# Lots of four edge tiles in a ring, and one sum for each (lot, block) step

## The chip, the cores and the metric

The kernel runs on one core of one Trainium2 chip. The core has five engines that run side by side: TensorE (PE, matrix products into PSUM), VectorE (DVE), ScalarE (ACT), GpSimd (POOL, which here mostly issues gathers) and SyncE (SP, which issues plain DMAs). The metric is the device time of one launch in microseconds. A change of this kernel's time by 1% is about what the runs can tell.

## The reference, cut to what matters

One layer of a graph network on 6250 nodes of 256 features and 100,000 edges. What the change touches is the graph attention with its segment sums:

```python
h = (x @ W).reshape(N, HEADS, F_HEAD)               # 8 heads of 32
a_src = jnp.einsum('nhf,hf->nh', h, att_src)
a_dst = jnp.einsum('nhf,hf->nh', h, att_dst)
e = jax.nn.leaky_relu(a_src[src] + a_dst[dst], NEG_SLOPE)
e_exp = jnp.exp(e - e_max[dst])
denom = jax.ops.segment_sum(e_exp, dst, num_segments=N)
out = jax.ops.segment_sum(e_exp / denom[dst] * h[src], dst, num_segments=N)
```

Beside it stand a linear attention over all nodes (`q`, `k` through `elu + 1`, `kv = k^T v`, `q kv` over a normalizer) and, after both are added, a mixture of experts with two of eight chosen for all tokens, a GELU between two products, and a layer norm. The edges come sorted by destination, and the destination is `6250 * uniform ** 2`, so low nodes have many edges and high ones few.

## The kernel before, in words

Nodes are cut into 49 blocks of 128 and edges into 784 tiles of 128. Three stages follow one another.

*Setup.* The nodes are normalized, turned on TensorE and projected (`project`, L881), and rows of 264 numbers (256 features and eight source terms) go to a table in HBM. From the last destination of each edge tile the kernel works out a list of 832 steps: each is a pair (edge tile, node block), and from one step to the next either the tile or the block moves on by one. GpSimd then gathers for each step the 128 destinations and the 128 sources of its tile (L551, `row_gathers`), and TensorE turns them (`turn_rows`, L906), so that step k has its destinations in column k of `dl` and its sources in column k of `srci`.

*Edges.* The loop runs in bodies of 16 steps, four quads of four. For a step, GpSimd gathers 128 rows of the table (L596). ScalarE makes one-hot matrices of the destinations, in one direction for the sum (`oh`, L707 and L717) and in the other for spreading (`oht`, L714 and L720). TensorE multiplies `oht` with the destination terms of the block (`spread_ad`, L966, f32, 16 columns), VectorE adds source and destination terms, applies the leaky slope and subtracts (L1333, L1336, L1339), ScalarE takes the exponential (`p_of`, L725 to L728), VectorE weighs the four gathered tiles in place (`weigh`, L1311), and TensorE multiplies each tile with its one-hot matrix (`sum_up`, L976), every tile of a quad into a bank of its own. VectorE adds each of the four banks to its block in `acc` (L1321). Source indices are copied for each quad by ScalarE (`stage`, L733). At the head of a body VectorE and TensorE load the 16 block addresses into registers (`blocks_of`, L362).

*Hooks.* Into bodies 1 to 25 the keys and values of the linear attention are hooked (`kv_h0`, `kv_h1`, `kv_h2`), at body 25 their sums are folded (`m_stage`), and in bodies 26 to 51 the queries are worked off (`att_h0` to `att_h4`): VectorE does L1376, L1382, L1383, L1389 and L1395 there. All engines run their lists in the order written; semaphores tie them together. A gather into a slot waits until its quad was summed (`summed`).

*After the edges* the sums are divided, added and normalized, and the experts run (L1155, L1165).

## Time and profile before

| | us |
|---|---|
| median of 3 runs (1576.74 to 1588.39) | 1579.24 |
| the profiled execution itself | 1574.23 |
| its span, first to last instruction | 1572.4 |
| TensorE busy | 1414.5 (90%) |
| VectorE busy | 977.1 (62%) |
| ScalarE busy | 998.8 (64%) |
| GpSimd busy | 977.8 (62%) |
| mean granted clock of TensorE | 0.904 of full |

The busy times are means over three stages that have different limits, and a busy TensorE is not one at its peak, since its products are pipelined and their ends are modelled. "Idle before" is the time an engine stood before a group of instructions, and the arrow names what released it; "issue" means that it waited for nothing the profile shows. The granted clock is 1.00 at 2.4 GHz and 0.50 at 1.2 GHz; values between are means over a stretch.

### The profile page before, as it was taken

What the parts mean: (1) busy time and instruction counts of PE and PEld (TensorE: products, weight loads), DVE (VectorE), ACT (ScalarE), POOL (GpSimd) and SP (SyncE); (2) the same over time, 40 slices, a digit from 0 to 9 for tenths busy, and PEclk for the clock granted to TensorE, in tenths of its full rate; (3) what the DMA queues carried; (4) which work ended last, traced back from release to release, by engine and by line L of the source; (5) the groups of instructions that cost most, each with busy time, mean ns of one, the idle gap of its engine ahead of it and who ended that gap; (6) DMA issues with size and microseconds to landing.
All of it is one profiled execution on the core that took longest, in us unless ns stands there. A gap on an engine that the chain in (4) does not pass through costs nothing.

```text
span 1572.4 us, 29242 instructions
## 1 busy us (share of the span) xinstructions
PE 1414.5 (90%) x6481; PEld 1082.3 (69%) x6482; DVE 977.1 (62%) x2574; ACT 998.8 (64%) x2754; POOL 977.8 (62%) x1095
## 2 busy tenths in 40 slices
PE   8868898989889998888999999999967999999998
PEld 6646776777777776677877777777733567566665
DVE  7546766667666766677768677677788424333242
ACT  3677877778777877688778778778737221211211
POOL 4757777777777777677777777777757323323231
PEclk9978999889898988899789789788889999999999
DMA  9845555555555555455555555555510200000000
GB/s 273 292 136 142 150 147 145 146 146 149 147 146 147 149 144 143 110 147 149 141 143 150 135 145 147 141 144 146 141 39 1 71 17 20 20 17 23 13 23 19
DMA packets 118173, 184.93 MB, mean 118 GB/s; under 512 B 23034, under 2 KB 91262, under 8 KB 118110
## 3 DMA queue, kind: packets, MB, share of 16 engines
q0 software_dynamic: 40384, 113.43, 27.7%
q1 hardware_dynamic: 47806, 43.86, 8.9%
q10 hardware_dynamic: 29952, 27.28, 7.5%
q8 instruction: 13, 0.21, 0.1%
q14 instruction: 18, 0.15, 0.0%
HBM read 164.81 MB, written 20.48 MB: 118 GB/s over the span
## 4 chain that ended last, share of the span: by engine, by line
PE 69%; DMA 11%; DVE 10%; issue 5%; POOL 4%; DVEq 1%; ACT 0%; SPq 0%; POOLq 0%
PE bank L976 23%; PE bank L1155 11%; PE bank L1165 11%; DMA work<-table,idx 10%; PE bank L966 8%; PE bank L997 4%; PE bank L1062 4%; DVE acc L1321 3%; PE bank L1034 3%; PE bank L987 2%; POOL work L596 1%; PE bank L1002 1%; DVE work L1458 1%; POOL work L551 1%; DVE acc L1451 1%
## 5 line engine op out<-in xcount | busy, mean ns | idle before, releaser
L596 POOL DMA_INDIRECT work<-table,idx x832 | 786.4, 945 | 279.0 <-issue 267.2
L976 PE MATMUL bank<-work 128*128 128x264 f32 x1664 | 499.5, 448 | 102.7 <-DVE acc L1321 97.3
L976 PEld LDWEIGHTS bank<-work 128*128 128x128 f32 x1664 | 311.4, 209 | 234.7 <-issue 109.8
L1321 DVE TENSOR_TENSOR acc<-acc,bank 128x264 f32 x832 | 356.9, 429 | 42.1 <-PE bank L976 0.9
L707 ACT ACTIVATE work<-iota_f,dl 128x128 f32<-128x128 f32 x832 | 263.4, 389 | 1.1 <-issue 1.1
L966 PEld LDWEIGHTS bank<-aa,work 128*128 128x128 f32 x1664 | 249.4, 215 | 20.9 <-issue 2.1
L1311 DVE TENSOR_TENSOR work<-work,bank 128x1024 f32<-128x1024 f32 x208 | 251.0, 1207 | 2.3 <-ACT bank L727 2.3
L855 ACT ACTIVATE work<-bank,work 128x512 f32<-128x512 f32 (+1 forms) x104 | 68.8, 661 | 268.4 <-PE bank L1155 268.0
L966 PE MATMUL bank<-aa,work 128*128 x1664 | 225.8, 269 | 0.8 <-ACT work L720 0.8
L1333 DVE TENSOR_TENSOR work<-work,bank 128x32 f32<-128x32 f32 x208 | 38.9, 187 | 231.0 <-PE bank L966 136.7
L725 ACT ACTIVATE work<-work 128x32 f32<-128x32 f32 x208 | 47.3, 227 | 212.0 <-DVE work L1339 211.6
L1155 PE MATMUL bank<-xT,work 128*128 (+1 forms) x416 | 172.0, 572 | 0.7 <-DVE work L1528 0.7
L1165 PE MATMUL bank<-work 128*128 128x256 f32 (+1 forms) x784 | 171.9, 378 | 0.0
L1165 PEld LDWEIGHTS bank<-work 128*128 128x128 f32 (+1 forms) x784 | 147.8, 189 | 26.9 <-issue 5.7
L714 ACT ACTIVATE work<-work,place 128x512 f32<-128x512 bf16 x208 | 149.2, 717 | 0.0
L717 ACT ACTIVATE work<-work,ones 128x512 f32<-128x512 f32 x208 | 147.0, 707 | 0.7 <-PEq L951 0.7
L720 ACT ACTIVATE work<-work,ones 128x512 f32<-128x512 f32 x208 | 146.9, 706 | 0.0
L640 POOL TENSOR_TENSOR work<-work,half 128x1 f32<-128x1 f32 x49 | 35.3, 721 | 172.9 <-DVE work L1556 169.2
L1155 PEld LDWEIGHTS bank<-xT,work 128*128 128x128 f32 x416 | 77.2, 192 | 88.4 <-issue 87.7
L1549 DVE TENSOR_TENSOR work<-bank,work 128x256 f32<-128x256 f32 x49 | 20.8, 425 | 163.7 <-PE bank L1165 163.2
L634 POOL TENSOR_TENSOR work<-work 128x256 f32<-128x256 f32 x49 | 35.7, 729 | 78.9 <-DVE work L1541 78.9
L1062 PE MATMUL bank<-m_sb,work 128*128 128x256 f32 x196 | 66.7, 479 | 0.0
(215 smaller groups left out, 1544.9 us busy)
## 6 DMA issues: line engine op xcount, KB each, us to landing
work<-dst_rows ACTq DMA_DIRECT2D x208, 128.0 KB, 3.4
work<-table,idx POOLq DMA_INDIRECT x832, 3.0
table<-work SPq DMA_DIRECT2D x12, 528.0 KB, 5.7
xn_d<-acc SPq DMA_DIRECT2D x6, 1024.0 KB, 7.4
work<-xn_d SPq DMA_DIRECT2D x24, 256.0 KB, 3.3
work<-in_x_dram SPq DMA_DIRECT2D x24, 256.0 KB
out_dram<-work SPq DMA_DIRECT2D x48, 128.0 KB, 1.7
acc<-in_x_dram SPq DMA_DIRECT2D x4, 1024.0 KB, 12.1
```

What stands on the lines that cost most here:

```text
L596: pool.indirect_dma_start(out=gath[:, j, :], out_offset=None, in_=table[:, :], in_offset=bass.IndirectOffsetOnAxis(ap=idx[:, j:j + 1], axi ...
L707: last = act.activation(away[1][:, t, :], iota_f[:], ACT.Abs, bias=dl[:, bass.ds(QUAD * q + t, 1)], scale=-1.0)
L714: act.activation(away[0], dlr[:, QUAD * (j % 4):QUAD * (j % 4) + QUAD, :], ACT.Abs, bias=place[:], scale=-1.0).then_inc(dlr_used, 1)
L717: act.activation(oh[j % 4], away[1], ACT.Relu, bias=ones[:, 0:1], scale=-1.0).then_inc(oh_made, 1)
L720: act.activation(oht[j % 2], away[0], ACT.Relu, bias=ones[:, 0:1], scale=-1.0).then_inc(oht_made, 1)
L966: last = pe.matmul(bank[2 if j % 2 == 0 else 7][:, o:o + 16], oht[j % 2][:, t, :], aa[:, 8:][:, bass.ds(b[t], 16)], start=True, stop=True)
L976: last = pe.matmul(bank[SUMS[t]][:, 0:ROW], oh[j % 4][:, t, :], gath[:, 4 * (j % 4) + t, :], start=True, stop=True)
L1062: last = pe.matmul(o, qn[:, m * 2 * P + t * P:m * 2 * P + t * P + P], m_sb[:, m, :], start=False, stop=(m == C - 1))
L1155: last = pe.matmul(bank[k % 4][:, 0:n], w1s[:, e, c, j * P:j * P + P], xTv[:, c, bass.ds(4 * P * g, n)], start=(c == 0), stop=(c == C - 1))
L1165: last = pe.matmul(bank[4 + t][0:min(P, n - t * P), 0:D], hT[:, k, t * P:min(t * P + P, n)], w2s[:, k, :], start=(k == 0), stop=(k == EJ - 1))
L1311: dve.tensor_mul(h, h, p_bank(j).unsqueeze(3).broadcast_to([P, QUAD, HEADS, FH])).then_inc(weighed, 1)
L1321: dve.tensor_add(sums, sums, bank[SUMS[t]][:, 0:ROW]).then_inc(added[t], 1)
```

## The change

Edge tiles are put into lots of four (512 edges). The list of steps is now made of pairs (lot, block), 196 + 48 = 244 steps, where it had 832 (tile, block) steps. A lot that spans several blocks is gathered once and used in several steps.

- GpSimd gathers 196 lots, four gathers each, into a ring of four lots (`gathers`, L645), and waits for `lot_free` before it writes a slot again.
- SyncE waits in order for each lot's landing and counts it in `arrived`, and waits for the last step of a lot to be weighed before it counts `lot_free` (`lots`). It copies the source indices by DMA, for 16 tiles at a time, instead of ScalarE for four. For this it loads four counts into registers once for each four lots.
- The weighing goes to a buffer of its own (`wgt`, two), since a lot may be weighed for more than one block.
- TensorE sums the four tiles of a step in one PSUM bank (`start` at the first, `stop` at the last), so VectorE adds once for each step, not four times.
- The destination terms are kept as three bf16 parts; `spread_ad` multiplies them with a bf16 one-hot (48 columns), and VectorE adds the three parts in `whole_ad` (L1409).
- VectorE makes the one-hot for spreading (`one_hot_of_dst`, L1404, bf16); ScalarE no longer does.
- A body is four steps of what were quads; there are 61. At its head VectorE loads four block addresses, four lot addresses and four counts (`blocks_of`, `lots_of`, `counts_of`).
- The hooks of the queries stand in three bodies of four; the input for the hooks is fetched by ScalarE's queue, which was SyncE's. The key sums come out of the key and value product by a column of ones.
- In the setup the source rows are read straight from the input, cast on GpSimd and turned on TensorE (`turn_srcs`); only the destinations are gathered, eight of them, and turned after the projection.

The head of VectorE's first loop, before:

```order
L1415 UNCONDITIONAL_BRANCH
L1415 ISA
L362 TENSOR_LOAD brow_acc
L1330 REGISTER_ALU
L1331 ISA [waits gathered10,gathered11,gathered9,gathered8]
L1333 TENSOR_TENSOR work<-work,bank2 128x32 [waits ad_made]
L1321 ISA [waits added3,summed]
```

The same place now, as far as the loads go (`L381`, `L391` and `L387` load registers):

```order
L1518 ISA
L381 TENSOR_LOAD brow_acc
L391 ISA
L391 TENSOR_LOAD lot_at
L387 REGISTER_ALU
L387 TENSOR_LOAD lot_in
L387 ISA x3
L387 TENSOR_LOAD lot_in
L387 ISA x3
L387 TENSOR_LOAD lot_in
L387 ISA x3
L387 TENSOR_LOAD lot_in
```

One register load became six, and each of the four single ones is followed by its bounds tests and the next address.

A step of VectorE in that loop, before (a quad: four adds between the operations of the score):

```order
L1333 TENSOR_TENSOR work<-work,bank2 128x32 [waits gathered3,gathered2,ad_made,gathered1,gathered0]
L1321 ISA [waits added3,summed]
L1321 TENSOR_TENSOR acc<-acc,bank0 128x264
L1336 SCALAR_TENSOR_TENSOR work<-work 128x32 [waits et_made]
L1321 ISA [waits added0]
L1321 TENSOR_TENSOR acc<-acc,bank1 128x264
L1339 TENSOR_TENSOR work<-bank2,work 128x32 [waits el_made]
L1321 ISA [waits added1]
L1321 TENSOR_TENSOR acc<-acc,bank3 128x264
L1321 ISA [waits added2]
L1321 TENSOR_TENSOR acc<-acc,bank4 128x264
L1311 TENSOR_TENSOR work<-work,bank2 128x4x256 [waits p_made]
```

and now (one add, then the score of two steps ahead, the sum of the bf16 parts, the one-hot, the weighing):

```order
L1432 ISA [waits added,summed]
L1432 TENSOR_TENSOR acc<-acc,bank0 128x264
L1414 ISA [waits ads_made,arrived]
L1414 TENSOR_TENSOR work<-work,bank2 128x32
L1416 SCALAR_TENSOR_TENSOR work<-work 128x32 [waits et_made]
L1418 TENSOR_TENSOR work<-bank2,work 128x32 [waits el_made]
L1409 TENSOR_REDUCE bank7<-bank4 128x64 [waits ad_made]
L1401 ISA
L1404 TENSOR_SCALAR work<-work,place 128x512 [waits ad_made,dlr_in1]
L1425 ISA [waits summed,p_made]
L1425 TENSOR_TENSOR work<-work,bank2 128x4x256
```

Three adds went; `TENSOR_REDUCE` and `TENSOR_SCALAR` over 128x512 came in, and the operations of the score follow one another with nothing between them.

The core of the diff:

```diff
-STEPS = ET + NT - 1
-BODIES = STEPS // BODY
-SC = -(-STEPS // P)
+NB = NT - 1
+NQ = ET // QUAD
+WHOLE = EDGES // (QUAD * P)
+STEPS = NQ + NB
+BODIES = STEPS // 4
+KW = 256
+SC = KW * QUAD // P
 SW = SC * P
-WHOLE = EDGES // P
-NB = NT - 1
+SRC = -(-ET // P)
+SLOTS = 4
+LOT = QUAD * ROW
+NG16 = ET // BODY
 CH = 112
 CL = EP // CH
-SUMS = (0, 1, 3, 4)
-AD_AT = 448
-P_AT = AD_AT - QUAD * HEADS
+SUMS = (0, 1)
+ADS_AT = 0
+P_AT = ADS_AT + QUAD * 16
+KV = (6, 3)
...
+        def counts_of(eng, counts, k, n, most):
+
+            return [eng.value_load(counts[0:1, bass.ds(k + t, 1)], min_val=1, max_val=most) for t in range(n)]
+
+        def lots_of(engine, k, n):
+
+            return nc.values_load_multi_w_load_instructions(
+                lot_at[0:1, bass.ds(k, n)], engines=[engine], min_val=0, max_val=(SLOTS - 1) * LOT,
+                skip_runtime_bounds_check_because="one of SLOTS lots")[1]
...
+            def stage(g, h):
+                sp.dma_start(idx[:, BODY * h:BODY * h + BODY], srci[:, bass.ds(BODY * g, BODY)]).then_inc(idx_in[h], 16)
+
+            def lots(g, h, more=True):
+                last = counts_of(sp, lot_out, 4 * g - 4, 4, STEPS)
+                for j in range(4):
+                    sp.wait_ge(weighed, last[j])
+                    sp.sem_inc(lot_free, 1)
+                    sp.wait_ge(got[(j + 2) % 4], QUAD * 16 * g + (QUAD * 16 if j >= 2 else 0))
+                    sp.sem_inc(arrived, 1)
+                    if j == 1 and more:
+                        stage(g + 1, 1 - h)
+
+            sp.wait_ge(src_padded, 32)
+            sp.wait_ge(srci_made, 1)
+            stage(0, 0)
+            stage(1, 1)
+            for j in range(2):
+                sp.wait_ge(got[j], QUAD * 16)
+                sp.sem_inc(arrived, 1)
+            with sp.Fori(0, NG16 // 2 - 1) as u:
+                lots(2 * u + 1, 1)
+                lots(2 * u + 2, 0)
...
+            def gathers(g, h, lots=range(4)):
+                for j in lots:
+                    pool.wait_ge(idx_in[h], 16 * (g // 2) + 16 if isinstance(g, int) else 16 * g[1] + 16)
+                    if g != 0:
+                        pool.wait_ge(lot_free, 4 * (g if isinstance(g, int) else g[0]) + j - 3)
+                    settle(pool)
+                    for t in range(QUAD):
+                        pool.indirect_dma_start(out=gath[:, QUAD * j + t, :], out_offset=None, in_=table[:, :],
+                                                in_offset=bass.IndirectOffsetOnAxis(ap=idx[:, BODY * h + QUAD * j + t:BODY * h + QUAD * j + t + 1], axis=0)).then_inc(got[j], 16)
...
-            def one_hots(q, j, u):
-
-                act.wait_ge(dlr_in[j % 4], 16 * u + 16)
-                act.wait_ge(oht_made, q + 1)
-                act.activation(away[0], dlr[:, QUAD * (j % 4):QUAD * (j % 4) + QUAD, :], ACT.Abs, bias=place[:], scale=-1.0).then_inc(dlr_used, 1)
+            def one_hots(q, j):
+
                 act.wait_ge(away_made, q + 1)
-                act.wait_ge(summed, q + 1)
+                if after(q, 4):
+                    act.wait_ge(summed, q - 3)
                 act.activation(oh[j % 4], away[1], ACT.Relu, bias=ones[:, 0:1], scale=-1.0).then_inc(oh_made, 1)
-                act.wait_ge(dlr_used, q + 1 + 4)
-                act.wait_ge(ad_made, q + 1)
-                act.activation(oht[j % 2], away[0], ACT.Relu, bias=ones[:, 0:1], scale=-1.0).then_inc(oht_made, 1)
 
             def p_of(q, j):
                 act.wait_ge(eu_made, q + 1)
-                act.wait_ge(den_put, q + 1)
+                if after(q, 1):
+                    act.wait_ge(den_put, q)
                 act.activation(ev, eu[j % 2], ACT.Relu).then_inc(eu_pos, 1)
                 act.wait_ge(eu_pos, q + 1)
                 act.activation(p_bank(j), ev, ACT.Exp, scale=-1.0).then_inc(p_made, 1)
-                act.activation(gath[:, 4 * (j % 4):4 * (j % 4) + 4, D:ROW], ev, ACT.Exp, scale=-1.0).then_inc(den_put, 1)
-
-            def stage(q, j):
-
-                o = QUAD * (j % 4)
-                act.copy(idx[:, o:o + QUAD], srci[:, bass.ds(QUAD * q + BODY, QUAD)]).then_inc(idx_staged, 1)
+                if after(q, 2):
+                    act.wait_ge(summed, q - 1)
+                act.activation(wgt[j % 2][:, :, D:ROW], ev, ACT.Exp, scale=-1.0).then_inc(den_put, 1)
...
+                pe.wait_ge(oht_made, q + 1)
+                if after(q, 1):
+                    pe.wait_ge(ads_made, q)
                 for t in range(QUAD):
-                    o = AD_AT + 16 * t
-                    last = pe.matmul(bank[2 if j % 2 == 0 else 7][:, o:o + 16], oht[j % 2][:, t, :], aa[:, 8:][:, bass.ds(b[t], 16)], start=True, stop=True)
+                    last = pe.matmul(bank[4][:, 48 * t:48 * t + 48], oht[j % 2][:, t, :], parts[:, bass.ds(b, 48)], start=True, stop=True)
                 last.then_inc(ad_made, 1)
 
             def sum_up(q, j):
-                pe.wait_ge(oh_made, q + 1 + 1)
-                pe.wait_ge(den_put, q + 1 + 1)
+                pe.wait_ge(oh_made, q + 1)
+                pe.wait_ge(den_put, q + 1)
                 pe.wait_ge(weighed, q + 1)
+                if after(q, 2):
+                    pe.wait_ge(added, q - 1)
                 for t in range(QUAD):
-
-                    pe.wait_ge(added[t], q + 4 if t < QUAD - 1 else q + 5)
-                    last = pe.matmul(bank[SUMS[t]][:, 0:ROW], oh[j % 4][:, t, :], gath[:, 4 * (j % 4) + t, :], start=True, stop=True)
+                    last = pe.matmul(bank[SUMS[j % 2]][:, 0:ROW], oh[j % 4][:, t, :], wgt[j % 2][:, t, :], start=(t == 0), stop=(t == QUAD - 1))
                 last.then_inc(summed, 1)
...
-            def weigh(q, j):
-                dve.wait_ge(p_made, q + 1 + 2)
-                g = gath[:, 4 * (j % 4):4 * (j % 4) + 4, :]
-                h = g[:, :, 0:D].rearrange("p t (k f) -> p t k f", f=FH)
-                dve.tensor_mul(h, h, p_bank(j).unsqueeze(3).broadcast_to([P, QUAD, HEADS, FH])).then_inc(weighed, 1)
-
-            def score_and_add(score_q, js, u, add_q, b, adds_first=False):
-
-                def add(t):
-                    if add_q is not None:
-                        sums = acc[:, bass.ds(b[t], ROW)]
-                        if t == 0:
-                            dve.wait_ge(summed, add_q + 1 + 4)
-                        dve.wait_ge(added[t - 1], add_q + 5)
-                        dve.tensor_add(sums, sums, bank[SUMS[t]][:, 0:ROW]).then_inc(added[t], 1)
-
-                if score_q is None or adds_first:
-                    for t in range(QUAD):
-                        add(t)
-                    add_q = None
-                if score_q is None:
-                    return
-                for t in range(QUAD):
-                    dve.wait_ge(got[4 * (js % 4) + t], 16 * u + 16)
-                dve.wait_ge(ad_made, score_q + 1 + 2)
-                ad = bank[2 if js % 2 == 0 else 7][:, AD_AT:AD_AT + 16 * QUAD].rearrange("p (t k) -> p t k", t=QUAD)
-                dve.tensor_add(et, gath[:, 4 * (js % 4):4 * (js % 4) + 4, D:ROW], ad[:, :, 0:8]).then_inc(et_made, 1)
-                add(0)
-                dve.wait_ge(et_made, score_q + 1 + 2)
+            def lot(at):
+                return work[:, bass.ds(at, LOT)].rearrange("p (t f) -> p t f", f=ROW)
+
+            def one_hot_of_dst(q, j, u):
+                dve.wait_ge(dlr_in[j % 4], 16 * u + 16)
+                if after(q, 2):
+                    dve.wait_ge(ad_made, q - 1)
+                dve.tensor_scalar(oht[j % 2], dlr[:, QUAD * (j % 4):QUAD * (j % 4) + QUAD, :], place[:], None, ALU.is_equal).then_inc(oht_made, 1)
+
+            def whole_ad(q, j):
+                dve.wait_ge(ad_made, q + 1)
+                of = bank[4][:, 0:QUAD * 48].rearrange("p (t s k) -> p t k s", t=QUAD, s=3)
+                dve.tensor_reduce(ads_bank(j), of, AX_X, ALU.add).then_inc(ads_made, 1)
+
+            def score(q, j, at, lots_in):
+                dve.wait_ge(arrived, lots_in)
+                dve.wait_ge(ads_made, q + 1)
+                dve.tensor_add(et, lot(at)[:, :, D:ROW], ads_bank(j)[:, :, 0:8]).then_inc(et_made, 1)
+                dve.wait_ge(et_made, q + 1)
                 dve.scalar_tensor_tensor(out=el, in0=et, scalar=SLOPE, in1=et, op0=ALU.mult, op1=ALU.max).then_inc(el_made, 1)
-                add(1)
-                dve.wait_ge(el_made, score_q + 1 + 2)
-                dve.tensor_sub(eu[js % 2], ad[:, :, 8:16], el).then_inc(eu_made, 1)
-                add(2)
-                add(3)
+                dve.wait_ge(el_made, q + 1)
+                dve.tensor_sub(eu[j % 2], ads_bank(j)[:, :, 8:16], el).then_inc(eu_made, 1)
+
+            def weigh(q, j, at):
+                dve.wait_ge(p_made, q + 1)
+                if after(q, 2):
+                    dve.wait_ge(summed, q - 1)
+                h, w = (t[:, :, 0:D].rearrange("p t (k f) -> p t k f", f=FH) for t in (lot(at), wgt[j % 2]))
+                dve.tensor_mul(w, h, p_bank(j).unsqueeze(3).broadcast_to([P, QUAD, HEADS, FH])).then_inc(weighed, 1)
+
+            def add(q, j, b):
+                dve.wait_ge(summed, q + 1)
+                if after(q, 1):
+                    dve.wait_ge(added, q)
+                sums = acc[:, bass.ds(b, ROW)]
+                dve.tensor_add(sums, sums, bank[SUMS[j % 2]][:, 0:ROW]).then_inc(added, 1)
...
+            def body(i, hooks):
+                b = blocks_of(mybir.EngineType.DVE, brow_acc, ROW, 4 * i, 4)
+                if there(4 * i + 2):
+                    n = 4 if there(4 * i + 5) else 2
+                    at, lots_in = lots_of(mybir.EngineType.DVE, 4 * i + 2, n), counts_of(dve, lot_in, 4 * i + 2, n, NQ)
                 for j in range(4):
                     q = 4 * i + j
-                    more = not (last and j >= 2)
-                    score_and_add(q + 2 if more else None, j + 2, i + (j + 2) // 4, q, b[QUAD * j:QUAD * j + QUAD], last)
+                    add(q, j, b[j])
+                    if there(q + 2):
+                        score(q + 2, j + 2, at[j], lots_in[j])
+                    if there(q + 3):
+                        whole_ad(q + 3, j + 3)
+                    if there(q + 5):
+                        one_hot_of_dst(q + 5, j + 1, i + (j + 5) // 4)
                     if j in hooks:
                         hooks[j]()
-                    if more:
-                        weigh(q + 2, j + 2)
+                    if there(q + 2):
+                        weigh(q + 2, j + 2, at[j])
```

## Rows read from the trace of the kernel before

**Rows 1.** Busy time of each engine by stage (us, instructions), granted clock, DMA share, GB/s.

```profile
90.46:1162.90 1072.44, 961.97 (x4730) 780.31 (x4730) 747.50 (x1854) 845.84 (x2486) 786.40 (x832) 0.87 0.55 142
...
1162.90:1572.40 409.50, 380.66 (x1406) 244.33 (x1406) 173.57 (x527) 108.02 (x183) 146.17 (x175) 0.97 0.07 22
```

**Rows 2.** The page's groups: count, busy us, mean ns, idle before, releaser.

```profile
L596 POOL DMA_INDIRECT work<-table,idx x832 | 786.4, 945 | 279.0 <-issue 267.2
```

**Rows 3.** Timeline (start us, length us, line, operation), GpSimd, first and last gather.

```profile
90.46 0.97 POOL L596 DMA_INDIRECT work<-table,idx  x1 [4.51 <-DMA table<-work]
...
1150.44 0.95 POOL L596 DMA_INDIRECT work<-table,idx  x1 [0.30 <-issue]
```

**Rows 4.** Timeline, VectorE, a body with attention.

```profile
1050.39 0.43 DVE L1321 TENSOR_TENSOR acc<-acc,bank 128x264 f32 x1
...
1050.73 0.18 DVE L1336 SCALAR_TENSOR_TENSOR work<-work 128x32 f32<-128x32 f32 x1
...
1058.20 1.21 DVE L1311 TENSOR_TENSOR work<-work,bank 128x1024 f32<-128x1024 f32 x1
...
1059.33 0.18 DVE L1333 TENSOR_TENSOR work<-work,bank 128x32 f32<-128x32 f32 x1
...
1061.45 0.17 DVE L1382 TENSOR_SCALAR work<-bank 128x16 f32<-128x16 f32 x1
...
1061.82 1.16 DVE L1311 TENSOR_TENSOR work<-work,bank 128x1024 f32<-128x1024 f32 x1
...
1068.41 0.69 DVE L1395 TENSOR_TENSOR xT<-bank,work 128x512 f32 x1 [1.40 <-PE bank L1062]
...
1069.02 1.21 DVE L1311 TENSOR_TENSOR work<-work,bank 128x1024 f32<-128x1024 f32 x1
...
1070.76 0.19 DVE L1333 TENSOR_TENSOR work<-work,bank 128x32 f32<-128x32 f32 x1 [0.53 <-PE bank L966]
```

**Rows 5.** Timeline, VectorE, the first score, with no adds between.

```profile
99.15 0.19 DVE L1333 TENSOR_TENSOR work<-work,bank 128x32 f32<-128x32 f32 x1 [5.41 <-DMA work<-table,idx]
...
99.38 0.19 DVE L1336 SCALAR_TENSOR_TENSOR work<-work 128x32 f32<-128x32 f32 x1
```

**Rows 6.** Groups of VectorE by line, then the timeline of VectorE and GpSimd in the setup.

```profile
L1273 DVE TENSOR_REDUCE work<-aa 128x8 f32<-128x392 f32 x1 | 1.1, 1114 | 2.3 <-POOL aa L547 2.3
...
L1259 DVE TENSOR_SCALAR work<-work 128x128 f32<-128x128 int32 x7 | 1.5, 282 | 0.0
...
L1217 DVE TENSOR_REDUCE work<-work 48x1 f32<-48x781 f32 x1 | 1.0, 958 | 0.0
...
58.20 2.76 DVE L1202 TENSOR_SCALAR acc<-acc,work 128x256 f32<-128x256 f32 x8 [2.85 <-POOL work L516]
...
49.09 3.62 POOL L551 DMA_INDIRECT work<-dst_pad,work  x1 [0.18 <-issue]
...
59.89 0.94 POOL L551 DMA_INDIRECT work<-dst_pad,work  x1 [0.30 <-issue]
```

**Rows 7.** Timeline, places with a register load: VectorE after the flag, SyncE's expert loads.

```profile
92.57 0.57 DVE L1291 TENSOR_TENSOR work<-work,aa 128x392 f32<-128x392 f32 x1 [1.19 <-issue]
...
1221.10 1.55 SPq L469 DMA_DIRECT2D work<-in_L_ffn_W_dram  x2
...
1222.83 0.37 SPq L472 DMA_DIRECT2D work<-in_L_ffn_b_dram  x1
```

**Rows 8.** Timeline, TensorE, at the full clock and at half.

```profile
1104.36 1.94 PE L976 MATMUL bank<-work 128*128 128x264 f32 x8
...
1106.14 0.96 PE L966 MATMUL bank<-aa,work 128*128 x8
...
1106.95 1.97 PE L1034 MATMUL bank<-xT,wqs 128*128 x8
...
1119.86 3.87 PE L976 MATMUL bank<-work 128*128 128x264 f32 x8
```

**Rows 9.** Timeline, TensorE, turning the gathered rows in the setup.

```profile
76.38 1.76 PE L906 MATMUL bank<-ident,work 128*128 128x128 f32 x7 [6.92 <-DVE work L1259]
```

## What was predicted

> **What bounds the kernel now.** I read the stages first. From 0 to 90 us the layer norm, the projection and the tables are made; from 90.46 to 1162.90 us the edge stage runs [rows 1], with linear attention hooked into it; after that the second half of the layer, 409.5 us, which the change does not touch. So only two places can move: the edge stage, and how early it starts.
>
> In the edge stage TensorE looks like the limit (962 of 1072 us busy), but its gaps are not what sets the pace. The gathers are: 832 of them, 945 ns each, and the idle time before them is "issue", which is GpSimd's own time and no wait [rows 2]. One starts about every 1.26 us (945 ns and some 0.31 us). 831 such steps are 1047 us; the first and the last start 1060 us apart [rows 3]. The missing 13 us are one pause, where the sums of the key and value half are folded. Every (tile, block) step needs a gather of its own, so four steps cost 5.04 us, and TensorE, VectorE and ScalarE fit their work under that.
>
> **The change, part by part.**
>
> *Gathers.* 196 lots of four tiles give 784 gathers for 832; at 5.04 us for a lot the gathers need 988 us in all, 60 less. But the work is now in 244 steps, each (lot, block), and a step does not always bring a lot. A step moves on either by a lot or by a block, and the reference squares a uniform number for the destination: block b ends after 100000 x sqrt((b+1) x 128/6250) edges. Block 0 takes 28 lots, block 11 ends near lot 97, and in the last third a block takes two lots and three steps. Step 104, where the attention work begins, stands at lot 93; the last 140 steps share about 101 lots, so there the gathers allow 14.4 us for a body of four steps, against 17.9 before (93 x 5.04/26 = 18.0 in the first 26 bodies). The question is whether some engine needs more than 14.4 us there.
>
> *VectorE, one step.* The order of instructions shows what it now issues. One add of 128x264 for four: 0.34 us from start to start (1050.39 to 1050.73) [rows 4]. Three dependent 128x32 operations without adds between them, 0.2 us and then 0.23 each [rows 5]: 0.64. The weighing, same size, out of place: 1.13 from start to the next start (1058.20 to 1059.33) [rows 4]. New: a reduction that sums 192 numbers in threes with a stride. The bounds are 781 numbers in a row in 0.96 us and 392 strided ones in 1.11 us [rows 6]: with some 0.15 us that any of them takes, 0.35 and 0.62; I take 0.45. New: the one-hot of the destinations on bf16, 128x512. Seven 128x128 tensor_scalars take 1.5 us, 0.21 each, and eight 256 wide ones 2.76, 0.345 each [rows 6]: 128 elements more cost 0.13, so 512 cost 0.61 if bf16 goes no faster than f32, and 0.21 if it costs only what the small one does; I take 0.30, as half the bytes per element should put it nearer the small row. Sum: 0.34 + 0.64 + 1.13 + 0.45 + 0.30 = 2.86 us, 11.4 for a body. Before it was about 3.4 a step, against 5.04.
>
> *VectorE, the head of a body.* Before: one register load. After: six (blocks, lot addresses, and four single counts, each with two or three sequencer instructions behind it). What a load costs: between the weighing and the next body VectorE is idle 0.53 us (before 1070.76) [rows 4] with one load and the branch. Two other places price a single one: the flag's load and its branch hold VectorE for 1.19 us, and on SyncE the second of the expert loads lies between issues that start 1.15 us apart where the next pair is 0.58 apart (the double row ends at 1222.65, so its second issue of 0.40 starts at 1222.25), so 0.58 [rows 7]. Six at 0.58 are 3.5; 1.13 may hide under the weighing: 2.3. If nothing hides, 3.5; by the flag's row 4.5 or more. I take 3.0. The ends are 0.5 (all six as cheap as the one is now) and 6.0 (6 x 1.19 less 1.13).
>
> *VectorE, the attention hooks*, unchanged: three passes of 128x512 at 0.61 from start to start (1068.41 to 1069.02), and two small ones, 0.37 together (1061.45 to 1061.82) [rows 4]: 2.2 us. A body with attention is 11.4 + 2.2 + 3.0 = 16.6 us; a bare one 14.4; one with the key and value work 15.0, below the gathers' 15 to 20 in the first 26 bodies, so those stay bound by the gathers.
>
> *TensorE.* The f32 product that spreads the destination terms goes from eight passes (0.81 us, 1106.14 to 1106.95) to four bf16 matmuls; I take 0.4 and bound it by 0.1 and 0.81. The four 264 wide products stay at 1.78 us at the full clock of 2.4 GHz (1104.36 to 1106.14) [rows 8]. From the stage's row: 962 us less 208 x (1.78 + 0.81)/0.87 = 619 leaves 343 for the hooks; after it is 244 x 2.18/0.87 = 611, and 343 less 25 x 0.8/0.87 for the key sums that go, together 931 us, still 87% of the stage. A body with attention takes 4 x 2.18/0.87 + 6.7 = 16.7 us of TensorE, as much as VectorE. Two chains this even do not overlap perfectly: VectorE already stands 1.40 us for TensorE once in such a body (before 1068.41) [rows 4]. I add 1.0 us: 17.6.
>
> *ScalarE* loses two of three 128x512 passes and the index copy for each step and issues two kinds of DMA more; it had 846 of 1072 us. Priced at nothing: VectorE's longer chain covers it.
>
> *SyncE* becomes the one that tells VectorE of a landing and GpSimd of a free slot. It waits for lot L weighed before it looks for lot L+2; that was weighed a step earlier. Its four loads, 4 x 0.58 = 2.3 us, stand once in four lots, below one step. The ring holds 20 us of gathers. I price it at nothing; if it came late, it would add its 2.3 us once in four lots, at most 110 us.
>
> *Setup.* The gathers of source rows go (seven of 1.25 us), and TensorE no longer turns rows in the middle of the projection, where it stood 6.92 us for them and came out at half clock [rows 9]. The table is stored sooner: 8.5 us (7 to 9.5). The three casts and two subtractions for the bf16 parts (some 3 us) fall before the first lot has landed.
>
> **The sum.** The first gather starts at 90.5 - 8.5 = 82. Body 26 starts when lots 0 to 94 have landed and the step in hand is done: 95 x 5.04 + 3 + 4 = 486, so 568. The pause: 581. Then 26 bodies of 17.6 and nine of 14.4: 587, so 1168, for 1162.9 before. The span goes from 1572.4 to 1577.5, the profiled execution's own 1574.2 to 1579.3. The median shown, 1579.2, is 0.3% above that execution; I say **1580 us**. What the gathers give in the first half (some 45 us with the setup) the register loads and the 36 extra steps take back in the second.
>
> **Rivals.**
> 1. *The gathers stay the bound throughout.* If loads hide (0.5 us), a body with attention is 15.1 and a bare one 11.9 by VectorE, and the ring evens them out to the gathers' 14.4: 101 x 5.04 + 6 = 515 for 587, so 72 us less: 1507. For it: 0.53 us is all that is seen at a body's head now. Against: the four single loads each feed a bounds test at once. Halfway, 1545. Chance 0.27.
> 2. *Slower, by the register loads on VectorE.* Place: the head of each of the 35 last bodies. At 6.0 us a head, bodies are 20.6 and 17.4: 692 for 587, 1685. It decides from 3.5 us on (17 us more, over 1%). Halfway, 1630. Chance 0.21.
> 3. *Slower, by TensorE's clock.* The stage has a granted clock of 0.87, so a quarter of it is spent at 1.2 GHz, where 264 wide products take 3.87 us for eight as the trace gives them and not 1.94 [rows 8]. Shorter work and an idle head may bring more of that. At 0.70, a body with attention needs (8.7 + 5.8)/0.70 = 20.7 us: 81 more, 1660. It decides below 14.5/17.6 = 0.82. Against: the first half has slack, and a late TensorE is then busy without a gap. Chance 0.10.
> 4. *Slower, by the one-hot holding up GpSimd.* If each held a gather for its 0.3 us where the gathers bind, 104 x 0.3 = 31 us: 1611. Against: a gather that lies wholly inside eight tensor_scalars on VectorE took 0.94 us, as all in the stage do. For it: the very first gather of the program took 3.62 us beside such a run, though a first one may have reasons of its own [rows 6]. Chance 0.06.
>
> To the fourth, from the row first: one gather in a run of tensor_scalars went at its usual 0.94 us. The Trainium skill ("SBUF — State Buffer", section "SBUF: two separate sides") says that while VectorE runs an operation in a two-port mode, GpSimd is locked out and cannot write descriptors for its DMAs. By that rule the time would be rival 4's 1611; by the 0.94 us the term is nothing, and the sum goes by that.
>
> That the change doesn't do what it says (a ring that never runs ahead) I give 0.01. The forecast case has 0.35, and its own range is 1550 to 1605.
>
> **Numbers.** No change within 1% is what a measurement here can just tell. Faster than 1563: rival 1 and 0.03 of the forecast, 0.30. Slower than 1595: rivals 2 to 4 and 0.06, 0.43. Between: 0.27. For the range I leave out the fully hidden loads below 1515 and what lies above 1645, about one in ten on each side.
>
> **What would show it.** Right: gathers 1.25 us apart until about 570 us and then with waits on lot_free; VectorE over 90% busy with its head of body, idle "issue" of 2.3 to 3.5 us before the add there; the reduction near 0.45 us and the one-hot near 0.3; first gather near 82 us. Rival 1: gathers without waits to the end. Rival 3: granted clock under 0.82 after 570 us. Rival 4: gathers longer than 0.95 us. The forecast falls if the head costs under 1.5 us or over 4, or if dependent operations wait for ScalarE's exponentials, which I take as covered by the reduction and the one-hot.

## The result, and the profile after

The changed kernel takes 1592.03 us (median of 11 runs, 1587.82 to 1595.11), the kernel before 1577.18 (11 runs): a ratio of 1.0088, 95% interval 1.0065 to 1.0112. So it is slower, by 0.65 to 1.1%. The profiled execution took 1593.52 us. The forecast was 1580 with the range 1515 to 1645.

The stages of the changed kernel, from the windows view; the columns are those of [rows 1]:

```profile
83.37:1183.35 1099.98, 838.38 (x4138) 656.18 (x4138) 718.28 (x1882) 677.75 (x2154) 743.81 (x784) 0.87 0.53 138
1183.35:1591.70 408.35, 379.06 (x1406) 243.82 (x1406) 173.47 (x527) 108.02 (x183) 146.22 (x175) 0.98 0.07 22
```

The edge stage begins 7.1 us sooner than in [rows 1], ends 20.5 us later, and is 27.5 us longer, though every engine is busy for less of it: TensorE 838 us for 962, VectorE 718 for 780, GpSimd 744 for 786. Time went into waiting. The groups of the page (busy us, mean ns, idle before, releaser):

```profile
L650 POOL DMA_INDIRECT work<-table,idx x784 | 743.8, 949 | 346.9 <-issue 260.9
...
L1432 DVE TENSOR_TENSOR acc<-acc,bank 128x264 f32 x244 | 103.9, 426 | 289.8 <-issue 189.0
L1409 DVE TENSOR_REDUCE bank<-bank 128x64 f32<-128x192 f32 x244 | 86.8, 356 | 1.8 <-PE bank L1046 1.8
L1404 DVE TENSOR_SCALAR work<-work,place 128x512 bf16<-128x512 bf16 x244 | 87.5, 359 | 0.0
```

VectorE stands 290 us before its adds (L1432), and 189 of them are "issue": it waits for nobody but for its own sequencer (the part of the engine that loads registers and hands out the instructions), at 48 heads of a body. When does the bound change? GpSimd's timeline, the first gather, the first that waits for a slot, and the one after the fold:

```profile
83.37 1.04 POOL L650 DMA_INDIRECT work<-table,idx  x1 [4.95 <-DMA idx<-srci]
...
531.62 0.94 POOL L650 DMA_INDIRECT work<-table,idx  x1 [1.64 <-SPq L494]
532.86 0.94 POOL L650 DMA_INDIRECT work<-table,idx  x1 [0.30 <-issue]
...
581.22 0.94 POOL L650 DMA_INDIRECT work<-table,idx  x1 [8.36 <-SPq L494]
```

For 448 us the gathers run 1.25 us apart without one wait for a slot. From lot 89 on they no longer do: 51 gathers start after more than the usual 0.30 us of idle time, and 32 of these waits are put down to SyncE (L494). The ring is full, and VectorE is late. The fold of the keys shows what each half did. Its last copy, first in the kernel before, then in the changed one:

```profile
633.33 0.69 DVE L1370 COPY m_sb<-bank 128x512 f32<-128x512 f32 x1 [2.23 <-PE bank L1023]
```

```profile
578.36 0.69 DVE L1458 COPY m_sb<-bank 128x512 f32<-128x512 f32 x1 [2.24 <-PE bank L1099]
```

There the changed kernel is 55 us ahead. From there to the end of the edges the old one takes 530 us and the new one 605. So the gain is made in the first half and lost, with 20 us more, in the second. What a body of the second half looks like, on VectorE (start, length, line, operation):

```profile
671.29 0.43 DVE L1432 TENSOR_TENSOR acc<-acc,bank 128x264 f32 x1 [7.36 <-issue]
...
688.40 0.43 DVE L1432 TENSOR_TENSOR acc<-acc,bank 128x264 f32 x1 [3.09 <-issue]
688.74 0.18 DVE L1414 TENSOR_TENSOR work<-work,bank 128x32 f32<-128x32 f32 x1
688.96 0.19 DVE L1416 SCALAR_TENSOR_TENSOR work<-work 128x32 f32<-128x32 f32 x1
689.19 0.19 DVE L1418 TENSOR_TENSOR work<-bank,work 128x32 f32<-128x32 f32 x1
689.29 0.36 DVE L1409 TENSOR_REDUCE bank<-bank 128x64 f32<-128x192 f32 x1
689.56 0.34 DVE L1404 TENSOR_SCALAR work<-work,place 128x512 bf16<-128x512 bf16 x1
690.09 1.22 DVE L1425 TENSOR_TENSOR work<-work,bank 128x1024 f32<-128x1024 f32 x1 [0.19 <-ACT bank L775]
691.23 0.42 DVE L1432 TENSOR_TENSOR acc<-acc,bank 128x264 f32 x1
...
701.03 1.21 DVE L1425 TENSOR_TENSOR work<-work,bank 128x1024 f32<-128x1024 f32 x1
705.33 0.43 DVE L1432 TENSOR_TENSOR acc<-acc,bank 128x264 f32 x1 [3.09 <-issue]
```

A step without a hook takes 2.83 us (688.40 to 691.23), a body 16.9, of which 3.09 are the head with its six loads. Six heads, every fourth one, are far longer, 7.4 to 7.7 us (671.29): they are where the loop of four bodies turns (seven rounds, six turns); at 662.81 us VectorE's branch is taken, and its next instruction comes at 666.21. ScalarE stands at the same place ("issue" again, 17.4 us in six times). And the queue that fetches code moved 89 packets where the kernel before moved 18:

```profile
q14 instruction: 89, 0.72, 0.1%
```

TensorE in the same body:

```profile
689.89 0.27 PE L1046 MATMUL bank<-parts,work 128*128 x4 [1.17 <-DVE work L1404]
...
691.55 3.59 PE L1056 MATMUL bank<-work 128*128 128x264 f32 x8 [0.88 <-DVE work L1425]
```

It stands 1.17 and 0.88 us because VectorE came late out of its head, and the sum that follows takes 3.59 us where it takes 1.94 at the full clock [rows 8]. Not every such wait does this. In the body that starts at 618.50 us TensorE stands just as long, and the sum stays at 2.04; that body takes 16.3 us, not 16.9:

```profile
620.00 0.27 PE L1046 MATMUL bank<-parts,work 128*128 x4 [1.17 <-DVE work L1404]
...
621.65 2.04 PE L1056 MATMUL bank<-work 128*128 128x264 f32 x8 [0.90 <-DVE work L1425]
```

### The profile page after: what moved, and what is told of

It reads as the page before. It is cut to its first block, busy times and chain, and to the rows that moved or that the text cites. A ratio compares the mean times of both kernels' runs of the same rounds, so it can differ in the third digit from the quotient of the medians.

```text
span 1591.7 us, 28987 instructions
## 1 busy us (share of the span) xinstructions
PE 1287.2 (81%) x5888; PEld 956.5 (60%) x5889; DVE 948.5 (60%) x2598; ACT 828.6 (52%) x2419; POOL 929.4 (58%) x1043
## 3 DMA queue, kind: packets, MB, share of 16 engines
q0 software_dynamic: 37888, 106.55, 25.7%
## 4 chain that ended last, share of the span: by engine, by line
PE 50%; DVE 15%; issue 12%; DVEq 11%; DMA 5%; POOL 4%; ACT 3%; SPq 1%; ACTq 0%; POOLq 0%
PE bank L1056 18%; PE bank L1248 10%; PE bank L1238 10%; DVEq L387 6%; DVE work L1425 5%; DMA work<-table,idx 4%; POOL work L650 3%; DVEq L391 3%; PE bank L1138 2%; PE bank L961 2%; PE bank L1078 2%; PE bank L1118 1%; DVE work L1416 1%; DVE work L1414 1%; DVE work L1404 1%
## 5 line engine op out<-in xcount | busy, mean ns | idle before, releaser
L1056 PE MATMUL bank<-work 128*128 128x264 f32 x1952 | 575.8, 446 | 92.7 <-DVE work L1425 92.3
L1056 PEld LDWEIGHTS bank<-work 128*128 128x128 f32 x1952 | 412.6, 218 | 186.2 <-issue 93.5
L759 ACT ACTIVATE work<-iota_f,dl 128x128 f32<-128x128 f32 x976 | 311.9, 391 | 49.0 <-issue 17.4
L1432 DVE TENSOR_TENSOR acc<-acc,bank 128x264 f32 x244 | 103.9, 426 | 289.8 <-issue 189.0
L1046 PE MATMUL bank<-parts,work 128*128 x976 | 70.0, 193 | 156.3 <-DVE bank L1409 129.9
L1046 PEld LDWEIGHTS bank<-parts,work 128*128 128x128 bf16 x976 | 61.6, 105 | 223.1 <-issue 198.0
L767 ACT ACTIVATE work<-work,ones 128x512 f32<-128x512 f32 x244 | 172.5, 707 | 0.1
L1409 DVE TENSOR_REDUCE bank<-bank 128x64 f32<-128x192 f32 x244 | 86.8, 356 | 1.8 <-PE bank L1046 1.8
L1404 DVE TENSOR_SCALAR work<-work,place 128x512 bf16<-128x512 bf16 x244 | 87.5, 359 | 0.0
L1414 DVE TENSOR_TENSOR work<-work,bank 128x32 f32<-128x32 f32 x244 | 44.0, 180 | 27.8 <-SPq L496 25.7
L1078 PE MATMUL bank<-work 128*128 128x257 f32 (+1 forms) x196 | 58.0, 444 | 0.0
```

The source lines that it names most:

```text
L759: last = act.activation(away[1][:, t, :], iota_f[:], ACT.Abs, bias=dl[:, bass.ds(QUAD * q + t, 1)], scale=-1.0)
L767: act.activation(oh[j % 4], away[1], ACT.Relu, bias=ones[:, 0:1], scale=-1.0).then_inc(oh_made, 1)
L1046: last = pe.matmul(bank[4][:, 48 * t:48 * t + 48], oht[j % 2][:, t, :], parts[:, bass.ds(b, 48)], start=True, stop=True)
L1056: last = pe.matmul(bank[SUMS[j % 2]][:, 0:ROW], oh[j % 4][:, t, :], wgt[j % 2][:, t, :], start=(t == 0), stop=(t == QUAD - 1))
L1078: last = pe.matmul(bank[KV[m]][:, 0:D + 1], ph[0:k, t * D + m * P:t * D + m * P + P], xg[0:k, t, :], start=False, stop=(w == 1))
L1404: dve.tensor_scalar(oht[j % 2], dlr[:, QUAD * (j % 4):QUAD * (j % 4) + QUAD, :], place[:], None, ALU.is_equal).then_inc(oht_made, 1)
```

## The experiments

Theory A: the heads of VectorE, long by register loads, set the pace of the last 35 bodies. Rival B: TensorE, equally long, takes over at once. Theory C: the long fourth head is code loaded again where a long loop turns; rival D: it is the gathers' or SyncE's. Later came theory E: an idle TensorE loses its clock. All times are medians, most of four runs; the ratio is to the kernel before, run beside each. Line numbers differ a little from kernel to kernel.

| kernel | us | ratio (95%) |
|---|---|---|
| e1_counts_once | 1540.2 | 0.9746 (0.9714 to 0.9778) |
| e3_loads_doubled | 1749.2 | 1.1054 (1.1020 to 1.1089) |
| e4_unrolled | 1527.3 | 0.9643 (0.9608 to 0.9679) |
| e5_one_body_loop | 1608.3 | 1.0179 (1.0116 to 1.0242) |
| e6_unrolled_once | 1511.4 | 0.9557 (0.9488 to 0.9625) |
| e7_unrolled_dve | 1545.1 | 0.9760 (0.9692 to 0.9828) |
| e8_busy | 1572.2 | 0.9932 (0.9902 to 0.9963) |
| e9_busy_one | 1552.5 | 0.9803 (0.9734 to 0.9872) |
| e10_three_gathers | 1571.6 | 0.9934 (0.9906 to 0.9961) |
| e11_no_tests | 1508.7 | 0.9545 (0.9511 to 0.9579) |
| e12_loads_spread | 1501.4 | 0.9489 (0.9463 to 0.9515) |
| e13_spread_no_tests | 1492.9 | 0.9435 (0.9410 to 0.9460) |

### One load for the four counts

```diff
-at, lots_in = lots_of(mybir.EngineType.DVE, 4 * i + 2, n), counts_of(dve, lot_in, 4 * i + 2, n, NQ)
+at, lots_in = lots_of(mybir.EngineType.DVE, 4 * i + 2, n), counts_at_once(4 * i + 2, n)
```

> VectorE loads the four counts of lots at a body's head with one instruction instead of four; the two bounds tests of each value stay. Theory A (the heads of VectorE set the pace of the last 35 bodies; the changed kernel stands 3.1 us idle there, and three loads with their addresses are at least half of that): the head falls to about 1.4 us, 33 heads by 1.7 us give 56 us back, so 1535 us where the changed kernel has 1592. Theory B (TensorE needs as long as VectorE in these bodies, so it takes over): at most 15 us, 1577 or more. If the bounds tests are the cost and not the loads, the head stays near 2.5 and the gain is about 20 us.

Measured: 1540.2 us. A head as it now stands on VectorE:

```profile
675.09 0.43 DVE L1437 TENSOR_TENSOR acc<-acc,bank 128x264 f32 x1 [2.44 <-issue]
```

The windows view of 600 to 1050 us, first of the changed kernel, then of this one:

```profile
600.00:1050.00 450.00, 348.92 (x1785) 276.06 (x1783) 303.49 (x802) 281.35 (x900) 285.05 (x301) 0.87 0.51 133
```

```profile
600.00:1050.00 450.00, 352.74 (x1962) 282.24 (x1962) 332.55 (x881) 309.77 (x991) 309.73 (x327) 0.95 0.56 144
```

Theory A stands, B falls. The size is a surprise: the head fell by only 0.65 us, to where "the tests are the cost" had put it, and yet 52 us came back, not 20. A body went from 16.9 to 15.7 us, and the granted clock from 0.87 to 0.95.

### The suspected cost doubled

```diff
 at, lots_in = lots_of(mybir.EngineType.DVE, 4 * i + 2, n), counts_of(dve, lot_in, 4 * i + 2, n, NQ)
+counts_of(dve, lot_in, 4 * i + 2, n, NQ)
```

> The suspected cost is doubled: four more single loads of counts with their tests at each head of VectorE, whose values nothing uses. Theory A: some 0.6 us for each, 2.4 us a head, 84 us over the last 35 bodies, and some 20 us in those of the first 26 that had little slack left, so about 1690 us. Theory B (other engines set the pace): under 30 us more, at most 1620.

Measured: 1749.2 us, 60 more than theory A had it. The head before the add at 684.81 us is

```profile
684.81 0.43 DVE L1432 TENSOR_TENSOR acc<-acc,bank 128x264 f32 x1 [5.56 <-issue]
```

From the last weighing of a body to the next add it is 6.77 us (678.04 to 684.81) for 4.30 (701.03 to 705.33): 2.47 for four loads with their tests, 0.62 each. Bodies of the second half take 20 us for 17, and those of the first 20.5 for 17.4: there the whole addition showed where theory A had a third of it, so there was hardly any slack left.

### The loop of four bodies

```diff
-with dve.Fori(0, PAIRS // 3 - 1) as u:
+for u in range(PAIRS // 3 - 1):
```

on VectorE, ScalarE and TensorE in the first kernel, on VectorE alone in the second. A third one keeps a loop on all three engines, but of one body (below, VectorE's); for that the bare bodies, which stood between those with attention, all go to the end:

```diff
-with dve.Fori(0, PAIRS // 3 - 1) as u:
-    for v in range(3):
-        body(A + 1 + 4 * u + v, att(3 * u + 1 + v))
-    body(A + 4 + 4 * u, {})
+with dve.Fori(1, PAIRS - 1) as r:
+    body(A + r, att(r))
```

> The loop of four bodies (seven rounds, on VectorE, ScalarE and TensorE) is written out, so no branch goes back over four bodies; nothing else changes. Theory C (every fourth head of VectorE is idle 7.6 us and not 3.1 because code is loaded again when the branch goes back over a long loop): seven by 4.4 us, 31 us less, about 1561 us, all heads near 3.1, and the packets of the instruction queue change. Rival D (the long head is the gathers' or SyncE's doing, since it comes once in four bodies, about a dozen lots): unchanged at 1590 us, and the long heads stay.

> Only VectorE's loop of four bodies is written out; ScalarE and TensorE keep theirs. If the whole gain of writing it out is VectorE's (no code loaded again: 7 x 4.4 = 31 us; heads of 2.44 for 3.09: 17 us; a TensorE that stands shorter and keeps its clock: 17 us), this gives the same 1527 us. If ScalarE's and TensorE's branches cost as much on their own (ScalarE stood 2.45 us where the loop turns), the long heads stay partly and it is 1540 us or more.

> The queries are hooked into consecutive bodies 27 to 48 in a loop of one body (22 rounds) on VectorE, ScalarE and TensorE, and all bare bodies stand at the end, instead of three with and one without in a loop of four. Theory C: no long heads, 31 us back, but each head then has a branch and costs what the heads of the first loop cost (3.9 against 3.1 us), 22 by 0.8 = 17 us, so about 1578 us. Rival: the bare bodies in between let the ring fill and TensorE catch up; without them the time stays at 1592 or rises.

Measured: 1527.3, 1545.1 and 1608.3 us. Written out, no head is longer than 3.2 us, and the code queue moved 50 packets, not 89:

```profile
q14 instruction: 50, 0.41, 0.1%
```

Theory C stands and D falls: gathers and lots are the same, and the long heads are gone. When the code queue moves its packets says the same. In the changed kernel five fall into the 8 us around the first turn (664 to 672 us),

```profile
q14 instruction: 5, 0.04, 1.3%
```

none into the ordinary bodies from 674 to 696 us, and the loop of one body moves none at all from 610 to 1020 us. The turns are six, not the seven of the expectation: 6 x 4.5 = 27 us. Of the 65 us that came back, heads of 2.44 us (the addresses are constants now, no register arithmetic) give 26 x 0.65 = 17. The other 21 are what is left; a TensorE that stands shorter and stays fast (granted clock from 600 to 1050 us 0.95 for 0.87) is the likely part of it. A head of VectorE in this kernel, and TensorE behind it:

```profile
684.52 0.43 DVE L1432 TENSOR_TENSOR acc<-acc,bank 128x264 f32 x1 [2.44 <-issue]
```

```profile
686.07 0.27 PE L1046 MATMUL bank<-parts,work 128*128 x4 [0.37 <-DVE bank L1409]
...
687.65 2.02 PE L1056 MATMUL bank<-work 128*128 128x264 f32 x8 [0.83 <-DVE work L1425]
```

The Trainium skill ("Runtime: NRT & Kernel Launch", section "Instruction fetch mechanics") says that a taken branch to code outside the two pages at hand has to fetch it first. By that rule a loop over one body is free of it as long as the body lies in those two pages, and the runs agree: the loop of one body has no long heads and moved 29 packets.

With VectorE alone written out the long heads are gone too, but 18 us of the gain are missing. In the body that follows the turn of the other engines' loops ScalarE starts late (first row), TensorE stands 2.06 and 1.10 us and then runs two sums at half clock (3.88 us at 728.99):

```profile
724.89 1.28 ACT L759 ACTIVATE work<-iota_f,dl 128x128 f32<-128x128 f32 x4 [2.81 <-issue]
```

```profile
727.00 0.27 PE L1046 MATMUL bank<-parts,work 128*128 x4 [2.06 <-DVE bank L1409]
...
728.99 3.88 PE L1056 MATMUL bank<-work 128*128 128x264 f32 x8 [1.10 <-DVE work L1425]
```

The loop of one body was expected at 1578 and gave 1608 (four runs, 1599 to 1616): a miss, and the most telling one. The time is where the rival had put it (1592 or more, since the bare bodies in between had let the ring fill and TensorE catch up). Its windows, four bodies of the same work:

```profile
687.00:703.80 16.80, 13.50 (x78) 10.92 (x78) 12.35 (x34) 11.57 (x37) 11.39 (x13) 1.00 0.56 143
703.80:724.20 20.40, 17.76 (x78) 14.04 (x78) 12.67 (x34) 11.69 (x37) 12.74 (x14) 0.75 0.45 125
765.00:785.50 20.50, 17.87 (x78) 14.15 (x78) 12.66 (x33) 11.69 (x37) 10.21 (x11) 0.75 0.44 118
785.50:802.70 17.20, 14.58 (x78) 11.76 (x78) 12.53 (x34) 11.58 (x37) 12.63 (x14) 0.90 0.53 141
```

One body takes 16.8 us at clock 1.00 and the next 20.4 at 0.75. The head is 3.6 us here (a branch is in it), TensorE stands 1.70 us and then 0.94 before the second sum, and that sum and the next run at half clock. But the body before it, the fast one, has the same head and the same two waits, and so have the five before that, all at 16.8 to 16.9 us:

```profile
688.44 0.27 PE L1043 MATMUL bank<-parts,work 128*128 x4 [1.70 <-DVE work L1399]
...
690.10 1.60 PE L1053 MATMUL bank<-work 128*128 128x264 f32 x6 [0.90 <-DVE work L1420]
```

(six of the eight products of that sum). This is how theory E arose; that a wait alone does not bring the clock down is seen here already.

### TensorE kept busy at the head

```diff
+def keep_busy(n):
+    for t in range(n):
+        pe.transpose(bank[3][:, P * (t % 4):P * (t % 4) + P], ident[:], ident[:])
...
+                    if warm and j == 1:
+                        keep_busy(4)
                     if there(q + 1):
                         sum_up(q + 1, j + 1)
+                    if warm and j == 0:
+                        keep_busy(6)
```

> Ten products of 128x128 that nothing reads are added to TensorE in each body of the loop of four (1.6 us at the full clock), at the places where it stands for VectorE at the head of a body: six before the destination terms are spread, four before the second sum. Theory E (the idle time of TensorE at the head lets its clock fall to half, and the next sum of 264 wide products takes 3.6 us for 1.9): the clock stays up, bodies of 17.1 us take 16.1, 28 bodies, so 1565 us, and the granted clock from 600 to 1050 us rises from 0.87 to 0.95. Rival F (the clock falls from the load as such, or the products come in the way): the clock stays at 0.87 or falls, and the time rises by up to 28 x 1.6 = 45 us.

> The same ten products in the kernel whose queries stand in a loop of one body (1608 us, bodies of 20.4 us at a granted clock of 0.75 beside bodies of 16.9 at 1.00). Theory E: nearly all bodies at 16.9 to 17.2 us, some 14 bodies by 3.3 us = 45 us less, 1563 us. Rival F: unchanged or slower than 1608 us.

Measured: 1572.2 us for 1592.0, and 1552.5 for 1608.3. Both with more work on TensorE. The same windows, of the first and of the second:

```profile
600.00:1050.00 450.00, 363.57 (x2135) 300.09 (x2134) 315.07 (x840) 294.38 (x941) 296.44 (x314) 0.95 0.54 138
```

```profile
600.00:1050.00 450.00, 377.40 (x2237) 309.40 (x2237) 334.81 (x892) 310.46 (x996) 306.62 (x324) 0.99 0.56 144
```

The granted clock rose from 0.87 to 0.95 and from 0.85 to 0.99; in the second every body of the loop now takes 16.9 us. Theory E stands in this: where the waits for VectorE's head are filled, the fall to 1.2 GHz mostly goes, and F and the rival of the catching up fall, as TensorE had more to do and the bodies got shorter. The waits are needed for the fall, but they are not enough for it (620.00 and 688.44 us above); what decides when one is paid twice, as a wait and as a slow sum, is open. The heads themselves did not change (3.09 and 3.6 us).

### Do the gathers bind?

```diff
-                    for t in range(QUAD):
+                    for t in range(QUAD if isinstance(g, int) and g == 0 else QUAD - 1):
                         pool.indirect_dma_start(out=gath[:, QUAD * j + t, :], ...
```

> The changed kernel gathers three tiles of each lot but the first four instead of four (part of the sums is left out by that; all else runs as before). Where the gathers bind, a quarter of them goes; where VectorE binds, nothing. If the first 26 bodies are bound by the gathers and VectorE needs 12.5 + 0.7 + 3.9 = 17 us there against 17.4 to 20 now, they end some 40 us sooner (546 instead of 586), and the last 35 bodies stay at 17.1 us: 1550 us. Rival (the gathers bind throughout): 196 x 1.25 = 245 us less. Rival (they bind nowhere): unchanged at 1592.

This kernel leaves out a quarter of the gathers, so its sums are not the layer's; SyncE's counts are lowered to match. Measured: 1571.6 us, between the forecast's 1550 and the rival's 1592. In the profiled execution body 26 starts at 559.9 us for 586.0, and the later bodies are as before. So the gathers bind in the first half and not in the second; but a quarter of them taken away gave only 26 us, as VectorE needs 17.2 to 17.4 us for a body there itself (the prediction had 15.0). GpSimd now waits for slots 252 us where it waited 81.

### What a load costs, and where it costs nothing

```diff
+lots_in = [c & 255 for c in nc.values_load_multi_w_load_instructions(
+    lot_in[0:1, bass.ds(4 * i + 2, n)], ..., skip_runtime_bounds_check_because="a count of lots")[1]]
```

> In the changed kernel VectorE loads the four counts with one instruction and does not test their bounds (a mask with 255 in the arithmetic of the wait takes the tests' place); before, one load with the tests gave a head of 2.44 us and 1540 us. Theory G (of the 0.7 us that a single load with its tests costs, about 0.25 is the load and 0.45 its two tests): four values by 0.45 = 1.8 us off each head, which falls to near 1 us; bodies of 15.7 become 14.4 or so, the gathers take over, 1510 us. Rival (the tests run beside the weighing and cost little): 1535 to 1540 us.

Measured: 1508.7 us. The head is 1.31 us:

```profile
685.14 0.43 DVE L1432 TENSOR_TENSOR acc<-acc,bank 128x264 f32 x1 [1.31 <-issue]
```

From the last weighing to the next add the three kernels take 4.30 us (four loads), 3.66 (one load of four values, with the tests) and 2.52 (the same without tests). So one load for four gave back only 0.64, and the tests cost 1.14, 0.29 for each value. Theory G had 0.25 for a load and 0.45 for its tests. Why the one load gives so little stands in the trace of VectorE's sequencer (shortest, median and longest, in ns). In the changed kernel the load of one count, and the load of four lot addresses:

```profile
L387 DVEq TENSOR_LOAD <-lot_in x244: 297/307/327, 94.5 to 1174.1; - x122
L391 DVEq TENSOR_LOAD <-lot_at x62: 524/964/982, 93.9 to 1172.9; - x62
```

One value takes 0.31 us and four take 0.96, the four counts of this experiment too. A single load with its tests and the next address is 0.71 from load to load, and 0.62 without the address, which is what the doubled loads showed. The four block addresses (L381), however, are loaded in 0.36; why, no run here shows.

Three more kernels are written out and load the four counts at once. The first does only that. The other two also load the registers of the next body behind the first three weighings (from body 26 on), with and without the tests:

```diff
                         weigh(q + 2, j + 2, at[j])
+                    if early and j < 3:
+                        load(i + 1, (2, 1, 0)[j])
```

> The two edits that made it faster together: the counts loaded with one instruction, and the loop of four bodies written out. Written out, a body of the changed kernel takes 15.4 us with a head of 2.44; the single load takes another 0.65 to 0.8 us off each head, so VectorE alone would allow 14.7 us a body, near the 14.4 that the gathers allow. Theory A (the heads set the pace): 33 by 0.7 = 23 us below the 1527 of the kernel written out, 1504 us, and the gathers begin to bind in part of the bodies. Rival (TensorE needs about 14 us in a body at the full clock and takes over): 1520 us or more.

> On top of the kernel written out with one load for the counts (1511 us), the loads for the next body stand behind the first three weighings of a body, one at each, and none at the head, from body 26 on. Each then lies beside a weighing of 1.14 us. Theory A: the head's 2.05 us go but for the tests that stick out, VectorE would allow some 13.5 us a body, the gathers' 14.4 bind to the end: about 1500 us, waits of the gathers for a free slot near zero. Rival (a load in the middle keeps the engine waiting as long as one at the head): unchanged at 1511 us.

> As the one before, with the mask in place of the bounds tests. If the gathers bind to the end either way, the same 1500 us within 5; if the tests still stick out behind the first weighing, up to 20 us less than the one before.

Measured: 1511.4, 1501.4 and 1492.9 us. The first lies between theory A's 1504 and the rival's 1520; its gathers stand only 12 us in all beyond their usual 0.30, so they bind nearly to the end already. The second came out as expected, but it is not told apart from the first (1498.8 to 1503.9 and 1501.7 to 1516.1 us); the third is. With the loads spread the head is gone (0.06 us for 2.05); what VectorE still waits for is TensorE, about 1 us once in a body. With the tests, and without them:

```profile
675.13 1.22 DVE L1425 TENSOR_TENSOR work<-work,bank 128x1024 f32<-128x1024 f32 x1
677.45 0.43 DVE L1432 TENSOR_TENSOR acc<-acc,bank 128x264 f32 x1 [1.09 <-PE bank L1056]
```

```profile
677.59 0.43 DVE L1432 TENSOR_TENSOR acc<-acc,bank 128x264 f32 x1 [0.87 <-PE bank L1056]
```

The tests made a difference of 8 us, a little more than the 5 that were allowed for. Behind the first weighing they stick out by some 0.2 us: the load of the counts and its tests end at 677.23, after TensorE's sum (677.10).

In the last kernel the gathers run from 85.76 to 1074.02 us, 988 us, and 783 steps of 1.25 are 979: after the first they wait once, 5.6 us at the fold, and bind to the end.

```profile
1074.02 0.95 POOL L650 DMA_INDIRECT work<-table,idx  x1 [0.30 <-issue]
```

That kernel is 5.7% faster than the one before and 6.5% faster than the change as it was made (0.9435/1.0088). It is the change with a long loop written out and its register loads bundled, untested and spread. The lots, the ring and the one sum then give what rival 1 had computed (1507 us), and 14 us more.

## Why the prediction was right, and where it was not

The time, 1592 for 1580, and the class, no change by more than 1%, came out; the prediction had given that class the least chance of the three (0.27). The edges ended at 1183.3 us for a forecast of 1168. The last step of its sum has a slip: 0.3% above 1579.3 is 1584, not 1580. Step by step:

- **Gathers**: 1.25 us apart and no wait for a slot until 531.6 us (forecast: about 570). The head start at the fold was forecast as some 45 us with the setup and is 55. Setup: 7.1 us for 8.5. The wait of the gathers at the fold: 8.4 us for 13. Right in kind, with sizes somewhat off.
- **A step of VectorE**: 2.83 us for 2.86, but by errors that cancel: the score 0.55 for 0.64, the reduction 0.27 to the next start for 0.45, the one-hot 0.26 to 0.53 for 0.30 (the rest of that is a wait for ScalarE's exponential, 0.19).
- **The head of a body**: 3.09 us for 3.0 in most bodies, though the six loads are not alike: the trace has 0.36 and 0.96 us for the two loads of four values and 0.71 for each single one with its tests, where the sum had 0.58 for each. The 3.0 was chosen between bounds, and its closeness is luck in part. Wrong at every fourth: the step "six loads at 0.58, less what the weighing hides" took all heads as alike. The turn of a loop of four bodies was not in the sum, and it costs 4.5 us six times, 27 us. This is the step that failed. The order of instructions shows that loop, and the profile before could not price it, since its loops were of one body.
- **Key and value bodies**: mis-sized. 15.0 us of VectorE was forecast and about 17.3 measured, since the head in that loop is 3.86 us and TensorE is late there as well. The gathers' cover of the first half was nearly used up without our seeing it.
- **TensorE's lag of 1.0 us a body**: mis-sized, and the cause was another. Bodies of 16.9 to 17.3 us became 16.3 to 16.7 with TensorE kept busy, so it is 0.6. It is no imperfect overlap of two even chains, for they were not even: the four bf16 products took 0.10 to 0.13 us at the full clock for the 0.4 of the sum, and TensorE was busy 838 us in the stage for a forecast of 931. It is half clock in many of the bodies in which TensorE stood for the head. Where the head is gone, VectorE waits for TensorE about 1 us once in a body.
- **The sum**: the second half was forecast as 587 us and took 597: 27 us more for the turns, and 18 less for 26 bodies with attention of 16.9 us, not 17.6 (the nine bare ones took 131 for 130 without the turns: most 15.5 for 14.4, the last of all 8.5). Two misses of opposite sign made a good total.
- **SyncE** priced at nothing: right. VectorE waited for its counting of a landed lot (L496) 25.7 us in all, each time before 364 us, where the gathers bind; never in the second half.
- **"VectorE over 90% busy"** as a sign: wrong. It is busy 409 of 598 us after 567 us. A waiting sequencer does not count as busy, so the sign should have been the idle time before L1432.

The rivals: the first (gathers bind throughout, 1507) did not happen; the kernel in which only the loads and tests of the counts changed took 1508.7, so nearly all that kept it away were these. The second (register loads on VectorE) is the true mechanism of the second half, short of its 6.0 us a head. With ten loads and 5.6 us it came to 1749, above the rival's 1685, as the first half paid too. The third (TensorE's clock) was put down as a threshold at 0.82; the clock stayed at 0.87, as before, yet its mechanism was there: about 20 of the 1592 us (1572.2 with TensorE kept busy in the loop of four bodies). The fourth, a one-hot that holds up GpSimd, cost next to nothing: the gathers' mean is 949 ns for 945. But there is a trace of it. Of 784 gathers 14 in the loops took 1.01 to 1.06 us, each beside a one-hot (240 gathers overlap one, on average 954 ns), and three at the start took 1.24 and 1.31, beside long operations of VectorE:

```profile
87.22 1.24 POOL L650 DMA_INDIRECT work<-table,idx  x1 [0.30 <-DVE work L1380]
88.76 1.31 POOL L650 DMA_INDIRECT work<-table,idx  x1 [0.30 <-issue]
```

```profile
88.28 0.97 DVE L1387 TENSOR_TENSOR aa<-aa,parts 128x784 f32<-128x784 f32 x1
```

So the lock-out that the Trainium skill describes ("SBUF — State Buffer", section "SBUF: two separate sides") shows in the loops at most as 0.1 us on one gather in seventeen beside a one-hot, and twice at the start as 0.36 us beside an f32 operation of 0.97; no run here took it apart.

Not tried: keeping TensorE busy in the first loop, and spreading the loads there, where the values would have to cross the turn of a loop.

## What to carry to other kernels

When a change cuts the work of an engine but gives it more addresses and counts to load, cost the sequencer as an engine of its own: 0.62 to 0.71 us here for a tested single load, paid in full at the head of a body and mostly hidden behind a weighing of 1.14 us. Drop tests that are not needed, load several values at once (here four at once saved 0.64 us of 2.8), spread the loads under long operations, and do not make a loop so long that its code is fetched again at each turn. And where one engine's pause leaves TensorE idle, allow for what TensorE may then lose at half clock.

## What the runs showed of the hardware

- The turn of VectorE's loop of four bodies (354 instructions between two turns in the trace) cost 4.5 us beyond an ordinary head; the code queue moved 89 packets in all, against 29 with a loop of one body; the turn of a loop of one body cost about 0.5 to 0.8 (heads of 3.6 and 3.86 against 3.09).
- TensorE, after standing 1.17 and 0.88 us, ran its next sum at 1.2 GHz (3.59 us for 1.94) in one body, and after 1.17 and 0.90 us at 2.4 GHz (2.04) in another. With ten products that nothing reads in those places the granted clock rose from 0.87 to 0.95 and, in the other kernel, from 0.85 to 0.99. The added work made the two kernels 20 and 56 us faster.
- On VectorE's sequencer a register load of one value took 0.31 us, of two 0.52 to 0.55, of four 0.96, but 0.36 for the four block addresses; the bounds tests of a value took 0.29.
- The four bf16 products that spread the destination terms took 0.10 to 0.13 us from start to next start for all four at the full clock, the lower bound of what was priced at 0.4.
